# Projection, addition and moments of six steps inside attention's last group, and another order in the head of the second routing

## The edit

Projection, addition and moments of steps 0 to 5 (three batches) are done by `early` within the last group, at seven places of its 18 steps. The head of the second routing does them for steps 6 and 7 only. It takes the scales of 24 tiles at once and those of the last 8 later, and VectorE normalises instead of ScalarE, step by step; TensorE transposes one step ahead of the logits. The moments' tile moves to the shared ones. Besides, some semaphores of the state-space layer and of attention are merged into `cleared`, `parts_out` and `pool_turn`; those parts of the diff are left out here.

```diff
@@ -791,7 +788,7 @@
     with ExitStack() as ctx:
         sb, ps, _ = alloc(nc, ctx, f"{tag}r")
         sem = sh.ffn_sem("route")
-        stats = sb("stats", [P, TILES, 6])
+        stats = sh.stats
         mean = sb("mean", [P, TILES])
...
@@ -875,10 +872,18 @@
         ROUNDS = STEPS // ROUND
         AFTER_ATTENTION = tag == "f2"
 
+        LATE = STEPS - 2
+
         def both(stage, q):
 
             for n in range(ROUND * q, ROUND * (q + 1)):
                 stage(n)
+
+        def span_of(q):
+
+            if AFTER_ATTENTION:
+                return slice(0, LATE * GROUP) if q == 0 else slice(LATE * GROUP, TILES)
+            return slice(q * ROUND * GROUP, (q + 1) * ROUND * GROUP)
 
         ROUTE_FIRST, ROUTE_TAKEN, ROUTE_DIFF, ROUTE_PLACED, ROUTE_SOURCE = 12, 24, 25, 49, 68
         FIRST_CHOSEN = (ROUNDS - 1) * ROUND * GROUP
...
         def _(pe):
             def comb_transpose(n):
 
-                if n >= 2:
-                    pe.wait_ge(comb_ready, n - 1)
                 b, c = n // 2, n % 2
                 for j in range(GROUP):
                     heads = sh.comb[:, c * GROUP + j, b * (HEADS // HG):(b + 1) * (HEADS // HG), :].rearrange("p g c -> p (g c)")
...
                 t.then_inc(comb_psum, 1)
 
             def residual(n):
-                pe.wait_ge(comb_ready, n + 1)
-                if n >= 2:
-                    pe.wait_ge(res_added, (n - 1) * RES_ADDS)
+                pe.wait_ge(comb_ready, n - LATE + 1)
                 for j in range(GROUP):
                     t = nc.tensor.matmul(pR[n % 2][:, j, :], cT[n % 2][:, j, :], sh.Wo[:], start=True, stop=True)
                 t.then_inc(res_psum, 1)
@@ -956,18 +957,16 @@
                 t.then_inc(logits_psum, 1)
 
             if AFTER_ATTENTION:
-                both(comb_transpose, 0)
-                both(residual, 0)
-                both(comb_transpose, 1)
-                both(residual, 1)
-                both(comb_transpose, 2)
-            for q in range(ROUNDS):
+                both(comb_transpose, ROUNDS - 1)
+                both(residual, ROUNDS - 1)
+                h_transpose(0)
+                for n in range(STEPS):
+                    if n + 1 < STEPS:
+                        h_transpose(n + 1)
+                    logits(n)
+            for q in range(0 if AFTER_ATTENTION else ROUNDS):
                 both(h_transpose, q)
                 both(logits, q)
-                if AFTER_ATTENTION and q + 2 < ROUNDS:
-                    both(residual, q + 2)
-                if AFTER_ATTENTION and q + 3 < ROUNDS:
-                    both(comb_transpose, q + 3)
             pe.wait_ge(hT_ready, STEPS)
             pe.wait_ge(logits_ready, STEPS)
...
         @block.scalar
         def _(act):
             def comb_copy(n):
-                act.wait_ge(comb_psum, n + 1)
-                if n >= 2:
-                    act.wait_ge(res_psum, n - 1)
+                act.wait_ge(comb_psum, n - LATE + 1)
                 nc.scalar.copy(cT[n % 2][:], pC2[n % 2]).then_inc(comb_ready, 1)
 
             def deviations(q):
-                span = slice(q * ROUND * GROUP, (q + 1) * ROUND * GROUP)
+                span = span_of(q)
                 act.wait_ge(merged, (q + 1) * MERGE_STEPS)
                 nc.scalar.activation(std[:, span], var[:, span], ACT.Sqrt, scale=1.0 / D, bias=eps[:]).then_inc(std_done, 1)
 
...
                 nc.scalar.copy(hT[:, n * GROUP * P:(n + 1) * GROUP * P], pT[n % 2][:]).then_inc(hT_ready, 1)
 
             if AFTER_ATTENTION:
-                both(comb_copy, 0)
-                both(comb_copy, 1)
+                both(comb_copy, ROUNDS - 1)
+                deviations(0)
+                for n in range(STEPS):
+                    if n == LATE:
+                        deviations(1)
+                    h_copy(n)
             if not AFTER_ATTENTION:
                 nc.scalar.copy(place_nos[:], spread(place_no_bf[:], PORTION)).then_inc(nos_ready, 1)
-            for q in range(ROUNDS):
+            for q in range(0 if AFTER_ATTENTION else ROUNDS):
                 deviations(q)
                 both(normalised, q)
                 both(h_copy, q)
-                if AFTER_ATTENTION and q + 2 < ROUNDS:
-                    both(comb_copy, q + 2)
             if AFTER_ATTENTION:
                 nc.scalar.copy(place_nos[:], spread(place_no_bf[:], PORTION)).then_inc(nos_ready, 1)
...
 
             def residuals(n):
                 if AFTER_ATTENTION:
-                    dve.wait_ge(res_psum, n + 1)
+                    dve.wait_ge(res_psum, n - LATE + 1)
                     x = X[:, n * GROUP:(n + 1) * GROUP, :]
                     nc.vector.tensor_tensor(x, x, pR[n % 2], ALU.add).then_inc(res_added, 1)
                 else:
...
                                                        ALU.add).then_inc(res_added, 1)
 
             def moments(n):
-                dve.wait_ge(res_added, (n + 1) * RES_ADDS)
+                dve.wait_ge(res_added, (n + 1 - (LATE if AFTER_ATTENTION else 0)) * RES_ADDS)
                 for t in range(n * GROUP, (n + 1) * GROUP):
                     nc.vector.bn_stats(stats[:, t, :], X[:, t, :]).then_inc(stats_done, 1)
 
             def scales(q):
-                span = slice(q * ROUND * GROUP, (q + 1) * ROUND * GROUP)
-                dve.wait_ge(stats_done, (q + 1) * ROUND * GROUP)
+                span = span_of(q)
+                if AFTER_ATTENTION:
+                    dve.wait_ge(stats_done, q * ROUND * GROUP)
+                else:
+                    dve.wait_ge(stats_done, (q + 1) * ROUND * GROUP)
                 merge_moments(nc, dve, stats[:, span, :], mean[:, span], scratch[:, span], var[:, span], merged, q * MERGE_STEPS)
                 dve.wait_ge(std_done, q + 1)
                 dve.wait_ge(merged, (q + 1) * MERGE_STEPS)
@@ -1147,7 +1149,28 @@
                 dve.wait_ge(consts, 1)
                 mark(nc.vector.tensor_tensor(taken[:, span, :], hot[:, 0, span, :], hot[:, 1, span, :], ALU.add))
 
-            for q in range(ROUNDS + 1):
+            def normalised_rows(n):
+                dve.wait_ge(rstd_done, 4 if n >= LATE else 2)
+                if n >= 2:
+                    dve.wait_ge(hT_psum, n - 1)
+                    dve.wait_ge(h_out[n % 2], n // 2 * 16)
+                normalise_rows(nc, dve, X, h, n % 2, n, mean, rstd, h_ready)
+
+            if AFTER_ATTENTION:
+                scales(0)
+                for n in range(STEPS):
+                    if n == LATE - 2:
+                        for late in range(LATE, STEPS):
+                            residuals(late)
+                            moments(late)
+                    if n == LATE:
+                        scales(1)
+                    normalised_rows(n)
+                    if n >= 2:
+                        biased_logits(n - 2)
+                choose(0, FIRST_CHOSEN)
+                both(biased_logits, ROUNDS - 1)
+            for q in range(0 if AFTER_ATTENTION else ROUNDS + 1):
                 if q < ROUNDS:
                     residuals(2 * q)
                     moments(2 * q)
...
@@ -1856,6 +1881,12 @@
         SPLIT_AT = STEPS_G - 1 - LEAD
         MT_AT = 11
 
+        EARLY_AT = (1, 3, 5, 8, 11, 13, 15)
+        EARLY_STEPS = len(EARLY_AT) - 1
+        pCT = pM[0][:, 1, :].rearrange("p (j n) -> p j n", j=GROUP)
+        pRes = pM[1][:, 1, :].rearrange("p (j n) -> p j n", j=GROUP)
+        PER_STEP = 2 + GROUP
+
         def max_base(g):
 
             if isinstance(g, int) and g == GROUPS - 1:
...
@@ -2095,6 +2126,22 @@
                     t = nc.tensor.transpose(pM[p][:, 0, j * P:(j + 1) * P], OT[half][:, j * P:(j + 1) * P], sh.ident[:])
                 t.then_inc(m_psum, 1)
 
+            def early(i):
+
+                if i >= 1:
+                    pe.wait_ge(early_done, PER_STEP * (i - 1) + 1)
+                    for j in range(GROUP):
+                        t = nc.tensor.matmul(pRes[:, j, :], cT[(i - 1) % 2][:, j, :], sh.Wo[:], start=True, stop=True)
+                    t.then_inc(early_psum, 1)
+                if i < EARLY_STEPS:
+                    if i == 0:
+                        pe.wait_ge(m_taken, max_event(GROUPS - 1, 0))
+                    b, c = i // 2, i % 2
+                    for j in range(GROUP):
+                        heads = sh.comb[:, c * GROUP + j, b * (HEADS // HG):(b + 1) * (HEADS // HG), :].rearrange("p g c -> p (g c)")
+                        t = nc.tensor.transpose(pCT[:, j, :], heads, sh.ident[:])
+                    t.then_inc(early_psum, 1)
+
             def body(g, s, loads):
                 for n in range(STEPS_G):
                     if n == 0:
...
@@ -2116,6 +2163,8 @@
                             weighted(g, s, part)
                         elif follows(g, -1):
                             weighted(g - 1, (s - 1) % OPERANDS, part)
+                    if not follows(g, 1) and n in EARLY_AT:
+                        early(EARLY_AT.index(n))
 
             pe.wait_ge(sh.qk_first[0], 64)
```

(53 more changed lines are left out.)

## The program it belongs to

```python
    combined = jnp.einsum('bhkq,bhkl->bhql', probs, v)
    out = combined.transpose(0, 2, 1, 3).reshape(b, n, HIDDEN)
    return out @ out_w.T + out_b
...
    xf = x.reshape(-1, Dm)
    logits = (xf @ Wr + br) / TAU
    top_val, top_idx = jax.lax.top_k(logits, 2)
...
    x = x + _L0_attn_b_ref(_layernorm(x, axis=-1), ...)
    x = x + _L0_ffn_ref(_layernorm(x, axis=-1), ...)
```

## Where the time went without the edit

| what | us |
|---|---|
| median of 3 runs | 1331.07 |
| lowest, highest | 1330.6, 1331.22 |
| the profiled execution's own time | 1329.93 |
| its span in the profile | 1328.1 |
| TensorE busy in the span | 1113.3 (84%) |
| VectorE busy | 972.0 (73%) |
| ScalarE busy | 862.0 (65%) |
| GpSimd busy | 542.1 (41%) |

### Profiler output for the unedited kernel

The page is one execution under the profiler, slowest core; times in us unless marked ns, Lnnn a source line. Parts: engine busy times, 40 slices in busy tenths (PEclk is TensorE's granted clock), DMA queues, the critical chain, the costliest instruction groups (busy, mean ns, idle before and its releaser), DMA issues. The chain is left out here.

```text
span 1328.1 us, 34211 instructions
## 1 busy us (share of the span) xinstructions
PE 1113.3 (84%) x9718; PEld 780.7 (59%) x9719; DVE 972.0 (73%) x2252; ACT 862.0 (65%) x2057; POOL 542.1 (41%) x628
## 2 busy tenths in 40 slices
PE   5699995869999974557998998989999878999991
PEld 4367674659999972322333333333333748999991
DVE  5688875876666656669997997979980795666666
ACT  4788885436666644432886887878887735666660
POOL 0356662056777761121221222221322046777771
PEclk9799996679999996665998999989999798999995
DMA  4000001601111114841112111211200341111117
GB/s 120 22 5 2 3 3 40 252 21 46 51 50 51 50 55 137 252 157 26 28 39 42 28 28 39 40 28 29 51 4 26 127 153 39 51 51 51 49 52 197
DMA packets 83431, 82.91 MB, mean 62 GB/s; under 512 B 17802, under 2 KB 68118, under 8 KB 83322
## 3 DMA queue, kind: packets, MB, share of 16 engines
q1 hardware_dynamic: 68730, 57.90, 15.5%
q0 software_dynamic: 10368, 21.53, 5.6%
q10 hardware_dynamic: 4224, 2.10, 0.5%
HBM read 51.99 MB, written 29.43 MB: 61 GB/s over the span
## 5 line engine op out<-in xcount | busy, mean ns | idle before, releaser
L2201 DVE TENSOR_REDUCE ag_cand<-ag_pM 128x8 f32<-128x1024 f32 (+2 forms) x288 | 339.1, 1220 | 33.9 <-PE ag_pM L2020 20.3
L2157 ACT ACTIVATE ag_Pt<-ag_pS 128x512 f32<-128x512 f32 x576 | 309.3, 601 | 83.6 <-PE ag_pS L2046 77.7
L2046 PE MATMUL ag_pS<-a_q,a_k 51*128 51x512 bf16 (+3 forms) x768 | 188.5, 337 | 11.8 <-issue 10.7
L2020 PE MATMUL ag_pM<-a_k,a_q 48*128 48x128 bf16 (+3 forms) x1152 | 174.1, 291 | 16.0 <-DVE ag_cand L2201 10.5
L2086 PE MATMUL ag_pO<-ag_Pt,a_vg 128*32 128x256 f32 (+2 forms) x2304 | 180.3, 396 | 0.4 <-POOL ag_Pt L1975 0.4
L784 POOL DMA_INDIRECT f_xg<-h_rows,f_source x152 | 149.3, 982 | 62.4 <-issue 36.6
L1975 POOL TENSOR_SCALAR_AFFINE_SELECT ag_Pt<-ag_Pt 128x512 f32<-128x512 f32 (+1 forms) x96 | 75.7, 789 | 230.2 <-ACT ag_Pt L2157 229.0
L2046 PEld LDWEIGHTS ag_pS<-a_q,a_k 51*128 51x128 bf16 x768 | 56.7, 95 | 140.3 <-ACT ag_Pt L2157 113.1
L1478 DVE SCALAR_TENSOR_TENSOR f2e_act_r<-f2e_pA,f2e_w,f2e_gl 128x128 f32<-128x128 f32 x228 | 66.0, 345 | 33.1 <-ACT f2e_gl L1432 31.6
L1478 DVE SCALAR_TENSOR_TENSOR f1e_act_r<-f1e_pA,f1e_w,f1e_gl 128x128 f32<-128x128 f32 x228 | 66.0, 345 | 31.1 <-ACT f1e_gl L1432 31.1
L1344 POOL DMA_INDIRECT results<-f2e_yb,f_row x76 | 75.6, 995 | 31.7 <-issue 21.7
(11 more groups left out here) (360 smaller groups left out, 2489.2 us busy)
## 6 DMA issues: line engine op xcount, KB each, us to landing
f_W<-in_We SPq DMA_DIRECT2D x8, 1152.0 KB, 11.1
qk_parts<-a_part SPq DMA_DIRECT2D x16, 384.0 KB, 3.1
a_q<-qk_parts SPq DMA_DIRECT2D x28, 192.0 KB, 3.8
a_k<-qk_parts SPq DMA_DIRECT2D x28, 192.0 KB, 4.3
f_We<-in_We SPq DMA_DIRECT2D x8, 576.0 KB, 12.3
all_big<-results SPq DMA_DIRECT2D x16, 256.0 KB, 3.3
qk_parts<-a_part SPq DMA_DIRECT2D x16, 256.0 KB, 3.6
f2e_back<-results SPq DMA_DIRECT2D x16, 256.0 KB, 5.5
```

The source lines that it names most:

```text
L2020: t = nc.tensor.matmul(pM[p][:, r, at * P:(at + count) * P], q[s][rows, j, qt * P:(qt + 1) * P], k[s][rows, j, first * P:(first + count) * ...
L2046: return nc.tensor.matmul(out[:, at * P:at * P + n], k[s][lanes, j, kt * P:(kt + 1) * P], q[s][lanes, j, tiles.start * P:tiles.stop * P], ...
L2157: nc.scalar.activation(Pt[u % UNIT_SLOTS][:, r, :], pS[slot][:], ACT.Exp, scale=SCALE).then_inc(s_taken, 1)
L2201: nc.vector.tensor_reduce(out, src, AX, ALU.max).then_inc(m_taken, 1)
```

## Timing with the edit

The kernel needs nearly the same time, 0.33% more.

The kernel takes 1335.39 us (median of 15 runs, 1332.13 to 1338.83) where the kernel before took 1331.07 us (15 runs, 1328.92 to 1333.73). The ratio is 1.0033 with a 95% interval of 1.0024 to 1.0041: about 4.3 us slower. The profiled execution took 1334.15 us, with a span of 1332.3 us.

A forecast was written before the change was run, and what follows sets the result against it. The prediction saw ScalarE's exponentials filling the last group and a chain between TensorE, ScalarE, VectorE and stores setting the head. Group plus 4.5 us, head minus 7.8 us: 3.3 us less, 1327.8 us, range 1323.5 to 1331.5 us.

The forecast's parts named there:

- the room on TensorE: Last attention group: 4 to 5 us free on TensorE, so about 8 us of inserted work lengthens it by 4.5 us.
- about 1.4 us a step: Last attention group: TensorE's price for one inserted step of four transposes and matmuls; six steps about 8 us.
- The way to the other side: Inserted work starves ScalarE, group grows over 8 us; half-speed TensorE binds the head: about 1334 us; slower by over 0.2%: 0.16.
- A gain of 7.8 us: Head of the second routing: shorter by about 7.8 us with six of eight steps' projection, addition and moments taken out.
- The saving behind the start of the choice of experts: End of the head: logits of the last tiles are ready before the first selection ends, saving 1.4 us.
- The start of the choice: Head: the first selection, of 24 tiles, starts near 1045.7 instead of 1051.98 us.
- The price of four normalisations: Head: four VectorE instructions normalise one step in an estimated 1.1 us, against 0.87 us for four moments.
- A step of 1.8 us: Head: each normalisation step takes near 1.8 us, as two buffers wait for a store landing 2.3 us after issue.
- its rival: Strongest slower case: group grows over 8 us, TensorE's half-speed steps bind the head, about 1334 us; slower by over 0.2%: 0.16.

## Looking back

### Why the prediction was wrong

**Main cause.** The change was forecast to bring 3.3 us (1327.8 us) and cost 4.3 us (1335.39 us). The last attention group became 9.2 us longer (32.22 to 41.45 us between VectorE's last normalisations of two groups), because TensorE had no room for the inserted work, where 4.5 us had been forecast. With TensorE's part, and what VectorE does with it, left out of the group, the group took 32.22 us again and the kernel 1325.98 us.

**The step that failed: the room on TensorE.** The prediction put 8 us of transposes and projections into the group and set against them "4 to 5 us of room" on TensorE, so that the group would grow by 4.5 us. It grew by 9.2 us. The work was priced somewhat low, at about 1.4 us a step: the two rows of the profile that it cites, 1.06 and 2.05 us for two steps, already give 1.56 us a step and 9.3 us for six, and in the changed kernel six times four matmuls and four transposes at 1.53 us are 9.2 us. The room was counted from the spacing of issues instead of the modelled ends. The profile of the kernel before shows TensorE 20.92 us busy of 22.20, and that was the truer figure. Spacing taken within one kind of matmul leaves out the change between kinds: a float32 matmul on its own between scores held TensorE for 0.42 us, one of four in a row for 0.25 us; eight records of weighted sums held it for 0.57 us and sixteen for 1.01 us, so 0.13 us of each such batch is not in its records. The group changes kind twice in each of its 18 steps, and 36 changes of 0.13 to 0.17 us are, as an estimate, the 5 us or more that had looked free. The Trainium skill, "TensorEngine Tiling (Array Packing)", section "Key Properties", says that changing the tiling mode drains the engine. The traces would fit that, since scores use 51 rows, sums 32 columns and the inserted matmuls the full array; but no run here shows a change of mode or isolates one, so the mechanism is argued and not shown.

That the growth is TensorE's occupation was shown by cutting the blocks into single matmuls and pairs of transposes, put between scores and sums: 14.5 us of occupation, 14.2 us of growth, TensorE busy 36.24 of 36.40 us, and 1339.3 us for the kernel. The way to the other side that the prediction named had two parts: each inserted block starves ScalarE in full and the group grows by over 8 us, and TensorE's steps at half clock bind the head, at about 1334 us. The first is what happened: exponentials waited 9.8 us for scores instead of 0.8 us. The second happened in large part, as follows.

**The second step that failed: the head's waits for logits.** A gain of 7.8 us was forecast and 3.3 us came (37.8 to 34.5 us); this miss of 4.5 us is about as large as the group's 4.7 us. The saving behind the start of the choice of experts came as forecast: from there to its end 9.6 us instead of 11.1 us. The start of the choice was forecast 20.5 us behind attention and came 24.9 us behind it. The price of four normalisations on VectorE (1.11 us against an estimate of 1.1) was right, and normalisation began 4.9 us behind attention against a forecast 4.3. A step of 1.8 us, set by the stores of the rows (2.3 us to landing), was not what came: VectorE waited for a store once, 1.51 us. What was left out are three waits of VectorE for logits, 4.06 us together (0.76, 1.65 and 1.65 us). TensorE's part of a step, transposes and logits, is 2.45 us at the lower clock, and in the new order VectorE stands behind it. With the same work in the group but the head in rounds of two and ScalarE normalising, as before, the head took 33.0 us and the kernel 1333.83 us: normalising on VectorE in single steps is no gain here but costs about 1.5 us in the profiles. With each step's logits put ahead of the next step's transposes the head took 36.2 us: one wait for logits went, but VectorE then waited 4.33 us for a square root that stood behind later work.

**The clock.** The mean granted clock of the head fell from 0.82 (in both profiles of the kernel before) to between 0.56 and 0.63 in all five kernels with the shortened head, also in the one with no TensorE work added to the group. In the changed kernel it was 1.00 from 1035.75 to 1041.75 us, a stretch in which TensorE was busy for 3.21 of 6.00 us, and 0.50 from 1043 to 1065 us, where both waits of 1.65 us lie. The prediction had the lower clock only in its rival, and tied to nothing. At the upper clock a step of TensorE took about 1.4 us (0.50 us from the start of four transposes to that of the logits, and up to 0.96 us of logits), 1.0 us less than at the lower. So, as an estimate, about 2 us of the two long waits are the clock's; no run held the order and changed the clock alone. Behind the choice, the 24 matmuls of the counts took 4.36 us where they had taken 3.90 us, and VectorE waited 1.38 us for them instead of 0.91 us.

**The sum, and what stays open.** In the profiles the group gives +9.2 us, the head -3.3 us, the rest from there +1.0 us: 6.9 us. The spans differ by 4.2 us and the timed medians by 4.3 us. Of the +1.0 us, 0.7 us may be spread: the rest took 265.1 and 265.8 us in two profiles of the kernel before, 266.0 us in the changed one. The missing 2.7 us lie ahead of the last group, where the change merges semaphores and nothing that computes. Of them, 1.3 to 1.6 us are spread at the start: the state-space stage starts at about 35.8 or 37.1 us in either kernel, and the profile of before had the late start, that of the changed kernel the early one. Counted from ScalarE's first normalisation of the first mixture, the last group began 768.6 and 771.0 us later in the two profiles of the kernel before and 767.5 to 768.5 us later in the five with the changed code. In all five the timed median is also lower, by 1.3 to 2.5 us, than the growth of group and head in the profile accounts for. Both point to a saving of 1 to 2.5 us by the shared changes ahead of the group; a kernel with the merged semaphores alone was not run, so it is not shown.

### What to carry to other kernels

Before work is put into a stage that looks bound by another engine, take the host engine's own busy share of just that stage as occupied (here 20.92 of 22.20 us) and not what its instructions would cost in one unbroken row; where kinds of matmul alternated here, each change cost about 0.13 to 0.17 us, over half of a 128-column float32 matmul. Price inserted matmuls from a place where they stand alone between others, and keep them in few blocks. A serial head that loses three quarters of its projection work is not shorter by that work: look for the wait that comes next (here VectorE's for logits, 4.06 us), and price TensorE's steps at its lower clock as well.

### What the runs showed of the hardware

- A float32 matmul of 128x128 by 128 columns held TensorE for 0.25 us in a row of four and for 0.42 us alone between bf16 score matmuls, at the upper clock. Transposes: four in a block 0.54 us, two alone 0.37 us. Weighted sums (128 rows, 32 columns): eight records 0.57 us, sixteen 1.01 us.
- In the head TensorE was at the lower level of its clock for about three quarters of the time or more in every kernel with the shortened head (means of 0.56 to 0.63), after a group of attention at a clock of 1.00 with TensorE busy for 94% of it or more. In the kernel before, with six more steps of projection in the head, the mean was 0.82 in both profiles, and 0.53 within the choice.
- Stretches within one level of the clock repeat to hundredths: the last group took 32.22 us in three profiles and 41.45 us in three others.
